# Two-layer graph network with a mixture of experts: a copy moved in the node pass, other routing batches, expert rows written in place of added

**Trace summary.** The page is one execution under the profiler, slowest core; times in us unless marked ns, Lnnn a source line. Parts: engine busy times, 40 slices in busy tenths (PEclk is TensorE's granted clock), DMA queues, the critical chain, the costliest instruction groups (busy, mean ns, idle before and its releaser), DMA issues.

```text
span 5433.3 us, 94896 instructions
## 1 busy us (share of the span) xinstructions
PE 3995.7 (74%) x18384; PEld 2852.2 (52%) x18385; DVE 2561.7 (47%) x8043; ACT 1642.8 (30%) x3940; POOL 3376.6 (62%) x3577
## 2 busy tenths in 40 slices
PE   4999677777767777775989667677766666666678
PEld 2444456555655555554557445455544444444557
DVE  6888556666655566664874322222211111111535
ACT  0222122222200000000223444445444444444534
POOL 0000677777777777776101577777777777776577
PEclk8999888899899898887999898999888888887599
DMA  2333454555555555554214433333333333334566
GB/s 80 144 137 144 135 138 140 141 142 140 144 152 158 154 161 159 160 154 128 76 65 152 128 112 112 112 111 113 112 112 112 113 113 113 112 109 119 155 120 106
DMA packets 399085, 691.23 MB, mean 127 GB/s; under 512 B 96624, under 2 KB 275616, under 8 KB 392020
## 3 DMA queue, kind: packets, MB, share of 16 engines
q0 software_dynamic: 171360, 435.98, 29.2%
q10 hardware_dynamic: 135244, 125.67, 7.9%
q1 hardware_dynamic: 92392, 128.55, 7.6%
HBM read 559.36 MB, written 130.78 MB: 127 GB/s over the span
## 4 chain that ended last, share of the span: by engine, by line
POOL 47%; issue 25%; PE 19%; DMA 5%; DVE 2%; ACT 1%; SPq 1%; POOLq 1%; ACTq 0%; DVEq 0%
POOL arena L713 46%; PE bank L2093 7%; DMA arena<-y_table,arena 2%; PE bank L2260 2%; PE bank L2310 2%; PE bank L2251 2%; PE bank L2004 1%; PE bank L2449 1%; DMA out_x<-arena 1%; PE bank L2417 1%; PE bank L2458 1%; PE bank L2322 1%; POOL out_x L987 1%; PE bank L2072 0%; PE bank L2241 0%
## 5 line engine op out<-in xcount | busy, mean ns | idle before, releaser
L2110 PE MATMUL bank<-arena 128*128 x7040 | 2073.7, 448 | 1098.5 <-SPq L533 888.8
L2110 PEld LDWEIGHTS bank<-arena 128*128 128x128 f32 x7040 | 1496.7, 221 | 1554.5 <-issue 1328.9
L713 POOL DMA_INDIRECT arena<-y_table,arena x1564 | 1496.7, 957 | 495.5 <-issue 463.8
L713 POOL DMA_INDIRECT arena<-z_table,arena x1564 | 1483.7, 949 | 493.0 <-issue 472.0
L1485 DVE TENSOR_TENSOR acc<-acc,bank 128x256 f32 x880 | 367.0, 417 | 1229.1 <-PE bank L2110 1211.0
L1180 ACT ACTIVATE arena<-iota,dl_t 128x128 f32<-128x128 f32 x1768 | 558.6, 387 | 272.6 <-PE bank L2378 267.1
L1529 DVE TENSOR_SCALAR arena<-iota,dl_t,arena 128x128 f32<-128x128 f32 x1764 | 498.4, 358 | 61.2 <-DVE arena L1524 33.3
L1184 ACT ACTIVATE arena<-arena,ones 128x512 f32<-128x512 f32 x442 | 318.9, 721 | 313.8 <-PE bank L2110 275.9
L2093 PE MATMUL bank<-arena 128*128 128x512 f32 x784 | 383.7, 612 | 40.5 <-ACT arena L1033 40.5
L917 POOL TENSOR_TENSOR arena<-arena,mhalf 128x1 f32<-128x1 f32 x49 | 27.3, 557 | 497.6 <-DVE arena L1415 497.6
L1500 DVE TENSOR_SCALAR arena<-arena,node_at 128x512 bf16<-128x512 uint16 x443 | 167.4, 378 | 325.2 <-DMA arena<-dst_rows 312.8
(11 more groups left out here) (397 smaller groups left out, 4981.3 us busy)
## 6 DMA issues: line engine op xcount, KB each, us to landing
arena<-dst_rows ACTq DMA_DIRECT2D x444, 128.0 KB
y_table<-arena SPq DMA_DIRECT2D x49, 1024.0 KB, 4.3
arena<-xn_t ACTq DMA_DIRECT2D x196, 128.0 KB
arena<-y_table,arena POOLq DMA_INDIRECT x1564
arena<-z_table,arena POOLq DMA_INDIRECT x1564
arena<-xn_by_expert SPq DMA_DIRECT2D x112, 129.5 KB, 2.5
xn_t<-arena ACTq DMA_DIRECT2D x98, 128.0 KB, 3.3
slice_weights_t<-arena ACTq DMA_DIRECT2D x49, 256.0 KB, 2.0
```

The source lines that it names most:

```text
L713: pool.indirect_dma_start(out=ring[:, at_:at_ + C], out_offset=None, in_=table, in_offset=bass.IndirectOffsetOnAxis(ap=idx_s[:, k:k + 1], ...
L2110: last = mm(bank[h % 2][:, 0:C], lhs[:, j, :], rows_, start=j == 0, stop=j == GRP - 1)
```

**Old kernel.**

| what | before |
|---|---|
| time, median of 3 | 5434.48 us (5433.63 to 5435.35) |
| profiled execution, its own time | 5435.07 us |
| its span | 5433.3 us |
| TensorE (PE) busy | 3995.7 us, 74% |
| GpSimd (POOL) busy | 3376.6 us, 62% |
| VectorE (DVE) busy | 2561.7 us, 47% |
| ScalarE (ACT) busy | 1642.8 us, 30% |
| mean granted TensorE clock | 0.888 |
| DMA over the span | 691.23 MB, 127 GB/s |

**Computes.**

```python
xn = _layernorm(x, axis=-1)
x = x + _L0_gnn_ref(xn, ...) + _L0_mix_ref(xn[None], ...)[0]      # _L0_gnn: means over x[src] per (dst, edge type), times W
x = x + _L0_ffn_ref(_layernorm(x, axis=-1)[None], ...)[0]
xn = _layernorm(x, axis=-1)
x = x + _L1_gnn_ref(xn, src, dst, ...) + _L1_mix_ref(xn[None], ...)[0]
x = x + _L1_ffn_ref(_layernorm(x, axis=-1)[None], ...)[0]

def _moe(tokens, router_w, w1, b1, w2, b2):      # inside _L1_ffn_ref
    logits = tokens @ router_w.T
    rw, re = jax.lax.top_k(jax.nn.softmax(logits, axis=-1), TOP_K)
    rw = rw / jnp.maximum(rw.sum(-1, keepdims=True), 1e-12)
    combine = jnp.zeros((N, E), tokens.dtype).at[jnp.arange(N)[:, None], re].set(rw)
    out = tokens
    for e in range(E):
        h = jax.nn.gelu(tokens @ w1[e] + b1[e], approximate=False)
        out = out + combine[:, e:e + 1] * (h @ w2[e] + b2[e])
    return out
```

**Modification.** In the node pass the copy of the turned tile comes between the evictions of the third and fourth banks. The routing has ten batches in place of eight, of other sizes; TensorE transposes a tile ahead of the router matmul of the tile before; the second scaled copy of each tile and its store to the output are gone, and two factors from which it can be had again travel with each scattered row (two words more). In the first half of the experts ScalarE rebuilds the residual from them (s_u), VectorE adds it to the expert's result, and GpSimd writes the rows; the second half adds as before. GpSimd gives one or two first-choice scatters per step, in turn.

```diff
@@ -53,8 +53,8 @@
 PAD_DST = 8191
 EPS = 1e-5
 NE = 8
-XW = C + 3
-BATCH = (8, 8, 8, 7, 6, 5, 4, 3)
+XW = C + 5
+BATCH = (4, 5, 6, 7, 7, 6, 5, 4, 3, 2)
 NBT = len(BATCH)
 BFIRST = tuple(sum(BATCH[:b]) for b in range(NBT))
 BMAX = max(BATCH)
@@ -103,7 +103,7 @@
                 "f2_o_mm f2_x2 f2_st f2_ag f2_var f2_rstd f2_xn f2_t f2_xnt f2_z_mm f2_z f2_keep",
                 "kv_k_mm kv_v_mm kv_sqk kv_sqv kv_v kv_ss kv_v1 kv_pv kv_root kv_inv kv_n1 kv_n2 kv_n3 kv_krs kv_kn "
                 "kv_dots_mm kq_mm kq_add",
-                "c_st c_ag c_x34 c_x4 c_x4_t c_x4t c_r_mm c_r c_var c_rstd c_small"):
+                "c_st c_ag c_x4 c_x4_t c_x4t c_r_mm c_r c_var c_rstd c_small"):
             for n_, step_ in enumerate(steps.split()):
                 take_turns(f"tile_step_{n_}", step_, NT)
         for s in range(2):
@@ -149,8 +149,6 @@
                 ("early_c", "kmax_mm", 0, "r_rank_mm"), ("early_d", "negmax", 0, "r_tiles"), ("early_e", "zerob", 1, "r_count_mm")):
             take_turns(lane, first, count_)
             take_turns(lane, then_, 0)
-        for j, lane in enumerate(("load_0", "load_1", "store_c_0", "store_c_1")):
-            take_turns(lane, f"s_out{j}", 0)
         for step_ in ("g0", "g1"):
             for h in range(RS):
                 take_turns(f"rows{h}", f"{step_}_rows{h}", 16 * GRP * len(range(h, G, RS)))
@@ -476,7 +474,7 @@
         c_veps = ar.take(NT)
         c_rstd = ar.take(NT)
         c_shift = ar.take(NT)
-        c_both = ar.take(NT)
+        c_inv = ar.take(NT)
         posf = ar.take(BMAX * 2).rearrange("p (t k) -> p t k", k=2)
         pos = ar.take(NT * 2, I32).rearrange("p (t k) -> p t k", k=2)
         after_c = ar.at
@@ -511,7 +509,7 @@
         b2_b = ar.take(8 * C).rearrange("p (e n) -> p e n", e=8)
         zero_t = ar.take(XW)
         s_x = [ar.take(XW) for _ in range(SPB)]
-        c_x34 = [ar.take(C) for _ in range(8)]
+        s_u = [ar.take(C) for _ in range(4)]
         ar = Arena(s_at)
         s_t = [ar.take(C) for _ in range(4)]
         s_y = [ar.take(C) for _ in range(4)]
@@ -841,9 +839,7 @@
                     first = (k * RH + NE * CAPT + j) * P
                     sp.dma_start(xs_d[first:first + P, :], zero_t).then_inc(sem(f"x4_zero{k}"), 16)
             for t in range(NT):
-                sp.wait_ge(*upto("c_x34", t + 1))
-                r = rows_of(t)
-                sp.dma_start(out[t * P:t * P + r, :], c_x34[t % 8][0:r, :]).then_inc(sem(f"s_out{t % 8}"), 16)
+                sp.wait_ge(*upto("c_x4", t + 1))
                 if t % 5 == 2 and t // 5 < NE:
                     sp.dma_start(w1_sb[:, t // 5, :, :], w1[t // 5, :, :].rearrange("(k p) n -> p k n", p=P)).then_inc(sem("w_moe_in"), 16)
                 if t % 5 == 4 and t // 5 < NE:
@@ -963,7 +959,9 @@
             def give(t):
 
                 if t in BFIRST:
-                    pool.wait_ge(*upto("r_pos", BFIRST.index(t) + 1))
+                    b_ = BFIRST.index(t)
+                    pool.wait_ge(*upto("c_back", 2 * (QUAD_OF[BFIRST[b_] + BATCH[b_] - 1] + 1)))
+                    pool.wait_ge(*upto("r_pos", b_ + 1))
                 scatter(t, 0)
 
             given, waiting = 0, []
@@ -976,11 +974,18 @@
                 for b_ in range(NBT):
                     if u == route_at(b_) + 4:
                         waiting += range(BFIRST[b_], BFIRST[b_] + BATCH[b_])
-                if waiting:
-                    give(waiting.pop(0))
-                    given += 1
+                for _ in range(1 + u % 2):
+                    if waiting:
+                        give(waiting.pop(0))
+                        given += 1
             for t in range(given, NT):
                 give(t)
+
+            def write_out(h):
+
+                pool.indirect_dma_start(
+                    out=out[:, :], out_offset=bass.IndirectOffsetOnAxis(ap=s_x[h].bitcast(I32)[:, C:C + 1], axis=0),
+                    in_=s_y[h % 4], in_offset=None, bounds_check=N - 1, oob_is_err=False).then_inc(sem(f"s_yout{h % 4}"), 16)
 
             def add_out(h):
 
@@ -991,11 +996,9 @@
 
             for t in range(SPB):
                 scatter(t, 1)
-            for j in range(8):
-                pool.wait_ge(*upto(f"s_out{j}", 16 * len(range(j, NT, 8))))
             for q in range(NSH):
                 pool.wait_ge(*upto("s_y", q + 1))
-                add_out(q % SPB)
+                write_out(q % SPB)
                 if q + SPB < NT:
                     scatter(q + SPB, 1)
             for j in range(4):
@@ -1015,25 +1018,33 @@
             if phase_end(act):
                 return
 
+            def evict(t_, s_, b_):
+                act.wait_ge(*upto(f"n0_y_mm{b_}", t_ + 1))
+                act.activation(ysb[s_][:, 512 * b_:512 * b_ + 512], bank[b_][:, :], ACT.Copy).then_inc(sem("n0_y_act"), 1)
+
+            def keep_turned(t_, s_, n_):
+                act.wait_ge(*upto("n0_t", t_ + 1))
+                if due(t_ - 1):
+                    act.wait_ge(*upto("n0_y_mm3", t_ - 1))
+                if due(16 * n_):
+                    act.wait_ge(*upto(f"n0_xnt_out{s_}", 16 * n_))
+                act.activation(xnt[s_], bank[4][:, 0:C], ACT.Copy).then_inc(sem("n0_xnt"), 1)
+                act.wait_ge(*upto("n0_xnt", t_ + 1))
+                alone(act)
+                act.dma_start(tile(xnt_d, t_), xnt[s_]).then_inc(sem(f"n0_xnt_out{s_}"), 16)
+
             for t, s, n in skewed(act):
-                if s[0] is not None:
-                    t_, s_, n_ = s
-                    if due(16 * n_):
-                        act.wait_ge(*upto(f"n0_y_out{s_}", 16 * n_))
-                    for b_ in range(4):
-                        act.wait_ge(*upto(f"n0_y_mm{b_}", t_ + 1))
-                        act.activation(ysb[s_][:, 512 * b_:512 * b_ + 512], bank[b_][:, :], ACT.Copy).then_inc(sem("n0_y_act"), 1)
+                if s[0] is None:
+                    keep_turned(*t)
+                    continue
+                t_, s_, n_ = s
+                if due(16 * n_):
+                    act.wait_ge(*upto(f"n0_y_out{s_}", 16 * n_))
+                for b_ in range(3):
+                    evict(t_, s_, b_)
                 if t[0] is not None:
-                    t_, s_, n_ = t
-                    act.wait_ge(*upto("n0_t", t_ + 1))
-                    if due(t_ - 1):
-                        act.wait_ge(*upto("n0_y_mm3", t_ - 1))
-                    if due(16 * n_):
-                        act.wait_ge(*upto(f"n0_xnt_out{s_}", 16 * n_))
-                    act.activation(xnt[s_], bank[4][:, 0:C], ACT.Copy).then_inc(sem("n0_xnt"), 1)
-                    act.wait_ge(*upto("n0_xnt", t_ + 1))
-                    alone(act)
-                    act.dma_start(tile(xnt_d, t_), xnt[s_]).then_inc(sem(f"n0_xnt_out{s_}"), 16)
+                    keep_turned(*t)
+                evict(t_, s_, 3)
             for s in range(2):
                 act.wait_ge(*upto(f"n0_xnt_out{s}", 16 * (NT // 2 + 1 - s)))
             if phase_end(act):
@@ -1219,11 +1230,7 @@
                 return
             for _, (ta, tb, tc), u in first_tiles():
                 if ta is not None:
-                    act.wait_ge(*upto("c_small", 2 * (QUAD_OF[ta] + 1)))
-                    if due(ta - 7):
-                        act.wait_ge(*upto(f"s_out{ta % 8}", 16 * (ta // 8)))
-                    act.activation(c_x34[ta % 8], acc[:, ta, :], ACT.Identity, scale=c_both[:, ta:ta + 1], bias=c_shift[:, ta:ta + 1]).then_inc(sem("c_x34"), 1)
-                    act.wait_ge(*upto("c_x34", ta + 1))
+                    act.wait_ge(*upto("c_small", QUAD_OF[ta] + 1))
                     act.activation(acc[:, ta, :], acc[:, ta, :], ACT.Identity, scale=c_rstd[:, ta:ta + 1], bias=c_shift[:, ta:ta + 1]).then_inc(sem("c_x4"), 1)
                 if tb is not None:
                     act.wait_ge(*upto("c_x4_t", tb + 1))
@@ -1256,6 +1263,11 @@
                     act.activation(s_w1[h % 4], own, ACT.Copy).then_inc(sem("s_w1"), 1)
                     if due(q):
                         activate(q - 1, (h + SPB - 1) % SPB, ex[h])
+                    if k == 0:
+                        act.wait_ge(*upto(f"s_in{h}", 16 * (i + 1)))
+                        if due(q - 3):
+                            act.wait_ge(*upto("s_y", q - 3))
+                        act.activation(s_u[h % 4], s_x[h][:, 0:C], ACT.Identity, scale=s_x[h][:, C + 3:C + 4], bias=s_x[h][:, C + 4:C + 5]).then_inc(sem("s_u"), 1)
             activate(NST - 1, SPB - 1, windows(act, NST + 1, 1, tile_exp, NE - 1)[0])
             phase_end(act)
 
@@ -1944,7 +1956,10 @@
                         sl = slice(QFIRST[q], QFIRST[q] + QUAD[q])
                         dve.wait_ge(*upto("c_rstd", q + 1))
                         dve.scalar_tensor_tensor(c_shift[:, sl], c_mv[:, sl, 0], -1.0, c_rstd[:, sl], ALU.mult, ALU.mult).then_inc(sem("c_small"), 1)
-                        dve.tensor_tensor(c_both[:, sl], c_rstd[:, sl], rdeg[:, sl], ALU.add).then_inc(sem("c_small"), 1)
```

(20 more changed lines are left out.)

**Outcome.** The kernel now needs 0.96% less time.

The changed kernel takes 5381.51 us (median of 4 runs, 5380.47 to 5383.11) against 5434.06 us of the kernel before on the same chip: a ratio of 0.9904, 95% interval 0.9888 to 0.9920, so 52.6 us less. The profiled execution has a span of 5380.3 us (before 5433.3 us).

What follows compares the result with a forecast made beforehand. TensorE was taken to pace the node pass, the router matmul's wait to lengthen routing steps, GpSimd to pace the experts' first half. Sum: 5434.5 - 37 - 15 - 4 = 5378 us, range 5346 to 5394.

Steps and rivals of the forecast that it cites:

- 48 pauses of 0.76 us: Node pass: TensorE's first matmul of each next tile waits for ScalarE's copy of the turned tile; about 37 us should go.
- Copied before that eviction, the tile is ready, and nothing else in that loop is as long: Node pass: with the copy ahead of the fourth eviction no wait remains; VectorE busy 33.4 of 40 us, TensorE 36.8.
- The routing was to give 15 us, of 20 possible: Routing: a step could fall from about 2.02 to 1.6 us, 20 us over 49 steps; 15 us was put.
- VectorE's added load: Routing: VectorE, busy 31.8 of 50 us, gets two more batches and three more small operations per group of tiles.
- the scatters start earlier: Routing: GpSimd's scatters start earlier with the change; no separate size given.
- a drain of a few us: Experts, first half: likeliest case counts only a shorter drain, 4 us in the sum.
- so I think the form of the request, not the adding, makes it dear: Experts, first half: a write would cost GpSimd as much as an add (1.57 us), so no gain per tile.
- The alternative that was priced: Experts, first half: if a write costs 0.99 us, 41 tiles save 0.58 us each, another 24 us.
- The way to the other side: Node pass: TensorE without pauses drops to granted clock 0.84, costing some 40 us net, about 5460 us; slower 0.02.

**Why the total came out as predicted though two of its terms did not.**

The kernel took 5434.1 us before and 5381.5 us with the change; predicted were 5378 us (5346 to 5394). The main causes of the 53 us are two. In the first half of the experts GpSimd sets the pace, and its request for a write takes 1.00 us where that for an add takes 1.55: with the adds put back alone the kernel took 5406.8 us, 23 us more by the ratios to the kernel before. And in the routing the transposes run ahead of the router matmul: with the old order put back alone it took 5393.3 us, 15 us more by the ratios, and 16.5 of the 19.9 us of that stage came back. The copy of the turned tile, moved ahead of the fourth eviction in the node pass, gives the third part, 9 us: the kernel before with that alone took 5425.5 us (ratio 0.9983, 0.9974 to 0.9993).

- The node pass was to give 48 pauses of 0.76 us, about 37 us. It gave 9.2. The step that failed is "Copied before that eviction, the tile is ready, and nothing else in that loop is as long". The mechanism was real: with TensorE's register load taken out of the loop, the moved copy brings the end of the pass from 578.2 to 531.1 us, even more than the 37. But in the kernel as it is, TensorE's sequencer loads nine windows into registers at each new tile. Before the change that load ended at 304.3 us and the copy at 304.55 us, 0.3 us apart, and on 11 of the 49 tiles the load ended last even then. The pause had two holders, and the prediction compared only the engines' busy times, in which a sequencer's load isn't counted. The tiles with a load of 0.85 us in place of 2.2 to 2.4 us lose their pause, the others keep one (0.55 to 1.20 us from the second tile on). Twelve pauses of 49 are gone, at 0.77 us each, which is about the 9 us measured. The Trainium skill, "DMA: Bandwidth & Descriptors", section "Latency and other measured facts", puts the floor of such a load at about 600 ns. The trace doesn't bear that out as a floor: in the gather stages TensorE's loads of four registers took 0.33 to 0.35 us. Of the loads of nine registers here the shortest took 0.84 us, and most about four times that page's figure.
- The routing was to give 15 us, of 20 possible: the router matmul would no longer wait 0.47 us a step for ScalarE's copy, with something taken off for VectorE's added load. It gave 19.9, and its loop fell from 101.1 to 81.2 us, 2.06 to 1.66 us a step. The wait is the forecast one, and the term was too low by what was taken off. Fewer batches bring no shorter time (5376.7 us with the old eight, ratio 0.9902 against 0.9904), so the number of VectorE's operations isn't what holds the stage. Yet the mean hides two kinds of step: without a stop a step takes 1.17 us, and most of the rest is waits for VectorE's small operations, 6.3 us of 40 by TensorE and 8.1 by ScalarE, which no run shortened. That the scatters start earlier shows no use either: with the old eight batches they start 23.1 in place of 16.3 us into the stage, and the stage takes 109.8 us both times. What ScalarE's dropped pass gives wasn't run alone; 3 us of the stage are left for it and the rest.
- The experts' first half was to give nothing but a drain of a few us, because a scatter of the last tile, with no add, also takes 1.57 us: "so I think the form of the request, not the adding, makes it dear". That step failed. That scatter is of 106 rows, all the others are of 128, and what makes it dear isn't what makes an add dear: it takes 1.56 us in the changed kernel too, beside writes of the same form as the adds at 1.00 us. One odd row was generalized to a group that it doesn't belong to. The alternative that was priced, 0.58 us on each of 41 tiles, 24 us, is what happened, 22.4 us over the stage: the pace of the 41 tiles with a scatter beside the request fell from 3.17 to 2.59 us, and that of the 15 tiles after them stayed (2.08 and 2.09 us), as GpSimd doesn't set it there.
- The errors were +28 us in the node pass, -5 in the routing and -18 in the experts, and nearly cancelled. The range held the time for that reason, by luck, and not because the sum was right.
- The way to the other side, a lower clock in a node pass without pauses, didn't come: 1.00 (2.4 GHz) was granted with TensorE busy 36.7 of 40 us, and also with the register load taken out, when it was busy 40.0 of 40.

**What to carry to other kernels.**

When the profile names one releaser for a pause, look at what else ends within a few tenths of a microsecond, the sequencer's register loads first, which aren't counted as busy: removing one of two holders gives little (9.4 and 1.4 us here), removing both gives all (48.5 us). If the first half of a sum of two contributions can be written in place of added, GpSimd's requests get shorter, 0.56 us each here, and that is time gained where GpSimd paces the stage, and only there. In a pipelined step, the operation that another engine must follow up should be issued first, and the one that only consumes the last round's result after it (16.5 us over 49 steps here).

**What was not expected of the hardware.**

- One register load of nine integers took 0.84 to 0.88 us in 13 tiles and 2.16 to 2.43 us in the other 36. The short ones are those of every fourth tile, whose nine 4-byte words begin at a multiple of 16 bytes in the table. The other loads of the trace fit this: TensorE's loads of four words took 0.33 to 0.35 us from a table where they begin at such a multiple, and 1.01 us in the middle from one where they begin 8 bytes past one. An estimate from these numbers is 0.25 us for each word that is loaded from such a place (1.01 / 4 and 2.17 / 9), and about 0.3 us for four words together that begin on a multiple (0.34, and 0.84 / 3). No run moved a table, so the cause is not shown.
- In the mean an indirect add took GpSimd 1.55 to 1.57 us, an indirect write of the same form 1.00 us, and a scatter of 128 rows 0.99 us, while a scatter of 106 rows took 1.56 to 1.58 us. Why the partial one is dear wasn't tried.
- The releaser that the profile names for TensorE's pauses in the changed node pass, ScalarE's fourth eviction, has nothing to do with them: with that eviction in place and the register load gone, the pauses are gone.
